# A graph network of two layers on one core: beginning reordered, phases interleaved, and t made in the buffer of x1

## Chip, core and metric

One NeuronCore of a Trainium2 chip runs the whole kernel in one launch. The metric is the device time of that launch in microseconds, lower is better. PE is TensorE, DVE VectorE, ACT ScalarE, POOL GpSimd, SP the queue of SyncE that here only starts DMAs.

## What is computed

x has 100000 rows (nodes) of 128 float32 values; there are 25000 edges with a source, a destination (sorted) and 128 attributes. The reference, cut to what matters (`norm` is a layer norm without gamma and beta):

```python
h = maximum(norm(x), 0)
msg = relu(concat(h[src], h[dst], edge_attr) @ msg_W1 + msg_b1) @ msg_W2 + msg_b2
agg = segment_sum(msg, dst)
upd = relu(concat(h, agg) @ upd_W1 + upd_b1) @ upd_W2 + upd_b2
x1  = x + norm(h + upd) * gamma + beta
h1  = maximum(norm(x1), 0)
m   = relu(concat(h1[src], edge_attr) @ W1a + b1a) @ W1b + b1b
agg = segment_sum(m, dst) / maximum(count(dst), 1)
out = x1 + relu(concat(h1, agg, u[0]) @ W2a + b2a) @ W2b + b2b
```

## The kernel before

**Tiling.** Nodes go in 98 pairs of 1024 rows (NP = 98), a row of 128 values per tile column block; edges in 49 groups of 512 (EG = 49). All is float32. The node part computes every node as if no edge ended in it; the rows of destination nodes are computed once more in the edge part, which overwrites them in out.

**First phase.** A loop over steps s from -4 to 102 stands in the program of each engine; each engine runs its own list in order, and semaphores couple them. In step s the kernel begins pair s+1 (transpose of normalised x, product with upd_W1, product with upd_W2), makes `t = h + upd` of pair s on DVE (L835) from psD, runs the affine of the layer norm of pair s-1 (L699, L707; first `t` in place, then from `t` into `n_x1`), adds x to it by a DMA that accumulates (L973), stores x1 (L285), and takes pair s-2 and s-3 through the second layer's node part (products with W2a and W2b, L463 to L474 and L410 to L421), whose output add is L819. Two steps share one edge group k = s // 2: its transposes into psU in the even step (L441), message and update products in the odd one (L408, L450 to L453), its scan (segmented sum) on DVE in the next even step (L804), its `o_ps` product (L399) after it, and its own layer norm (t at L867, stats one step on, affine at L811), so that x1 of destination rows is stored as edge rows (L295).

**Norms.** Stats of a step's tiles of all kinds go into one batch: `bn_stats` (L672), five small instructions (`variances`), a root on ACT (L574), reciprocal and shift on DVE (`invert`), and then ACT normalises tile by tile (L531).

**Lists.** `lists_first`, `lists_second`, `lists_third` on DVE make the edge lists, counts and folded weights in steps -2 and -1; rcount (a reciprocal of 49 x 512) is the last of them (L760), and `bias_split` follows in step 0. SP stores what they make in steps -1 to 2 and waits for it there.

**Second phase.** For i from -4 to 51: gathers of x1 rows by source (POOL, L1015), loads of the edge rows, attributes and lists (SP), stats and normalising on DVE (L898), transposes, product with W1a, W1b, scan, product with W2a, W2b, and a scatter of finished rows into out (L1027). Ahead of it every engine calls `first_phase_done` (L188 to L193): all outputs and all edge rows made and all of x1, out and edge rows stored. So no engine begins the second phase before the last store of the first has landed.

**What sets the order around the change.** Everything is in the order written; PSUM is four tensors of two banks (psT, psU, psV, psD) that both phases share, and the second phase lays its buffers over the first phase's `room` tiles. SP's queue issues in order too: L295 of the last edge group stands behind the store of the last output pair (L291).

Of the kernel before, what the change touches and what calls it, by code (L numbers as in the profile page):

```python
# [28 lines left out]
def build(nc, x, edge_attr_T, src_cols, dst_cols, next_cols, dst_rows, prev_rows,  # L29
# [5 lines left out]
    assert D == P and NP > 12 and EG >= 8  # L35
# [10 lines left out]
    with ctx:  # L46
# [14 lines left out]
        eps = sb("eps", [P, 1])  # L61
# [47 lines left out]
        n_xn, n_t, n_x1n, n_out = take(2), take(2), take(2), take(2)  # L109
# [9 lines left out]
        def row_room(k, dt=F32):  # L119
# [5 lines left out]
        samer, count, through, count2, ones_r, zeros_r, count3, rcount = (  # L125
            half[k][0:EG, :] for k in (v_half, v_half + 1, v_half + 2, v_half + 3,
                                       v_half + 4, v_half + 5, v_half + 6, v_half + 7))
# [3 lines left out]
        b_taken = [0]  # L131

        def take_half(n):
            b_taken[0] += n
            return half[b_taken[0] - n:b_taken[0]]

        b_xs, b_xd, b_xb, b_new = take_half(4), take_half(4), take_half(4), take_half(4)
        b_xsn, b_xdn, b_attrT, b_sT, b_dT = take_half(2), take_half(2), take_half(2), take_half(2), take_half(2)
        b_mT, b_uT = [take_half(2), take_half(2)], [take_half(2), take_half(2)]
        b_zT, b_sum, b_agg, b_same, b_rcount = take_half(2), take_half(2), take_half(2), take_half(2), take_half(2)  # L140
# [47 lines left out]
        def first_phase_done(eng):  # L188
            eng.wait_ge(N["out"], NP)
            eng.wait_ge(A["new"], EG)  # L190
            all_landed(eng, n_x1_stored, NP)
            all_landed(eng, n_out_stored, NP)
            all_landed(eng, a_stored, EG)  # L193
# [4 lines left out]
        def edge(e):  # L198
            return 0 <= e < EG
# [21 lines left out]
        def _(sp):  # L221
# [4 lines left out]

            sp.dma_start(dstc[:, :, :], dst_cols).then_inc(lists_in, 16)
# [3 lines left out]
            load_x(1)  # L231
            sp.dma_start(dstr, dst_rows).then_inc(rows_in, 16)
            sp.dma_start(prevr, prev_rows).then_inc(rows_in, 16)
            sp.dma_start(bias_rest[:, 0, :], free_rows[2:3, :]).then_inc(bias_in, 16)
            

            for s in range(FIRST, END):
# [6 lines left out]
                if s == 0:  # L244
                    sp.wait_ge(W["dve"], 8)
                    for r in range(6):
                        sp.dma_start(msg_upd_rows[r:r + 1, :], msg_upd_parts[:, r % 3, :]).then_inc(W["rows_in"], 16)
# [23 lines left out]
                if s % 2 == 0 and edge(e):  # L271
                    if edge(e - 1):
                        sp.wait_ge(A["sum"], e - 1 + 1)
# [798 lines left out]
```

## Time and profile before

| | us |
|---|---|
| median of three runs | 2338.78 (2334.18 to 2339.32) |
| profiled execution, time | 2340.09 |
| profiled execution, span | 2338.3 |
| PE busy | 2209.0 |
| DVE busy | 1950.4 |
| POOL busy | 1877.9 |
| ACT busy | 1607.0 |

The busy time of PE contains its modelled ends. The span holds a beginning in which engines wait for one another, a steady first phase, a hole at the change of phase, a steady second phase and a tail. A row of the timeline gives start, duration, engine, line, operation, output and input; brackets give the idle time before it and what ended it.

### The profile page before, as it was taken

Reading aid. Unit: us, or ns where it says so; the run is one execution under the profiler, and the core shown is the slowest. Engines: PE = TensorE matmul, PEld = TensorE weight load, DVE = VectorE, ACT = ScalarE, POOL = GpSimd, SP = SyncE. Lnnn points to the kernel's source line nnn. Section 1 sums busy time; section 2 is a strip of 40 time slices with the busy share of each in tenths; the row PEclk is TensorE's granted clock in tenths of the full one; section 3 lists DMA queues with packets and bytes.
Section 4 is the critical chain, followed back from the end, with each engine's and each line's share of the span. In section 5 each row is a group of like instructions: output and inputs, shape, how many; then the busy total and the mean of one; then the engine's idle time right before and its main releaser. Section 6 shows DMA issues by size and latency. Waiting matters only on the chain.

```text
span 2338.3 us, 38040 instructions
## 1 busy us (share of the span) xinstructions
PE 2209.0 (94%) x11138; PEld 1446.2 (62%) x11138; DVE 1950.4 (83%) x7314; ACT 1607.0 (69%) x3092; POOL 1877.9 (80%) x1527
## 2 busy tenths in 40 slices
PE   3899999999999999999999999999968999999997
PEld 2566666666666666666666666666644555555554
DVE  7899999999999999999999999999847677677663
ACT  3688888888888888888888888888833433334332
POOL 5788888888888888888888888888627888888876
PEclk8999999999999999999999999999989999999999
DMA  5546555564655556465555646555444444444441
GB/s 147 142 135 175 165 157 159 163 182 142 175 164 157 159 164 183 140 175 163 157 159 163 183 139 176 163 158 150 126 132 125 140 132 132 134 140 132 133 132 55
DMA packets 185564, 351.16 MB, mean 150 GB/s; under 512 B 37833, under 2 KB 90839, under 8 KB 185358
## 3 DMA queue, kind: packets, MB, share of 16 engines
q1 hardware_dynamic: 131150, 245.61, 31.2%
q0 software_dynamic: 51744, 101.48, 19.9%
q8 instruction: 90, 1.47, 0.3%
q10 hardware_dynamic: 2464, 1.64, 0.2%
q14 instruction: 116, 0.95, 0.2%
HBM read 220.91 MB, written 129.25 MB: 150 GB/s over the span
## 4 chain that ended last, share of the span: by engine, by line
PE 81%; POOL 9%; issue 5%; DVE 2%; ACT 1%; DMA 1%; POOLq 0%; SPq 0%; ACTq 0%; DVEq 0%
PE psD L353 17%; PE psU L331 16%; PE psV L331 16%; PE psT L326 8%; PE psD L344 8%; POOL out L931 4%; POOL room L927 4%; PE psD L331 3%; PE psD L350 3%; PE psU L326 2%; PE psV L451 2%; PE psU L344 2%; PE psV L452 2%; PE psV L344 2%; PE psV L450 1%
## 5 line engine op out<-in xcount | busy, mean ns | idle before, releaser
L531 ACT ACTIVATE room<-room,an_shift,an_rstd 128x128 f32<-128x128 f32 x1568 | 623.1, 483 | 10.1 <-DVE an_shift L691 7.0
L672 DVE BATCH_NORM_STATS2 an_stats<-room 128x6 f32<-128x128 f32 x2352 | 481.4, 277 | 9.3 <-DMA room<-x 5.9
L353 PE MATMUL psD<-W2bs,room 128*128 128x128 f32 x3136 | 402.1, 281 | 0.0
L353 PEld LDWEIGHTS psD<-W2bs,room 128*128 128x128 f32 x3136 | 364.8, 191 | 44.4 <-issue 44.4
L931 POOL DMA_INDIRECT row_map_scratch<-edge_row,rowidx x196 | 294.2, 1501 | 59.7 <-issue 59.7
L326 PEld LDWEIGHTS psT<-ident,room 128*128 128x128 f32 x1960 | 230.4, 142 | 172.0 <-issue 163.4
L927 POOL DMA_INDIRECT src_row<-row_map_scratch,srcc x196 | 286.4, 1461 | 59.7 <-issue 59.7
L326 PE MATMUL psT<-ident,room 128*128 128x128 f32 x1960 | 256.3, 274 | 45.7 <-ACT room L531 25.1
L941 POOL TENSOR_TENSOR room<-room,free_b 128x1024 f32<-128x1024 f32 x98 | 232.2, 2369 | 38.1 <-DVE room L707 23.0
L521 ACT ACTIVATE room<-psT 128x1024 f32<-128x1024 f32 (+1 forms) x294 | 251.3, 873 | 11.2 <-PE psT L326 11.2
L927 POOL DMA_INDIRECT room<-x_scratch,src_row x196 | 197.0, 1005 | 75.8 <-issue 57.0
L931 POOL DMA_INDIRECT out<-room,rowidx x196 | 205.1, 1046 | 61.8 <-issue 52.6
L927 POOL DMA_INDIRECT a_room<-x,dstc x196 | 193.0, 985 | 61.7 <-issue 55.4
L927 POOL DMA_INDIRECT a_room<-x,srcc x196 | 193.2, 986 | 59.3 <-issue 59.2
L835 DVE TENSOR_TENSOR room<-room,psD 128x1024 f32<-128x1024 f32 x98 | 119.6, 1221 | 120.7 <-PE psD L344 120.7
L699 DVE SCALAR_TENSOR_TENSOR room<-room,an_mean,free_b 128x128 f32<-128x128 f32 x784 | 215.9, 346 | 1.7
L707 DVE SCALAR_TENSOR_TENSOR room<-room,an_rstd,free_b 128x128 f32<-128x128 f32 x784 | 213.7, 343 | 0.0
L522 ACT ACTIVATE room<-psV,cols 128x512 f32<-128x512 f32 x98 | 62.0, 684 | 214.6 <-PE psV L331 214.6
L344 PEld LDWEIGHTS psD<-upd_W2s,room 128*128 128x128 f32 x1568 | 189.9, 195 | 26.3 <-issue 23.5
L331 PE MATMUL psU<-room,upd_W1s 128*128 128x512 f32 x392 | 188.4, 604 | 13.9 <-ACT room L521 13.9
L344 PE MATMUL psD<-upd_W2s,room 128*128 128x128 f32 x1568 | 194.2, 278 | 1.2 <-ACT room L522 1.2
L331 PE MATMUL psV<-room,W2as 128*128 128x512 f32 x392 | 185.2, 595 | 3.1 <-ACT room L521 2.2
(118 smaller groups left out, 3943.9 us busy)
## 6 DMA issues: line engine op xcount, KB each, us to landing
room<-x SPq DMA_DIRECT2D x98, 512.0 KB
room<-x POOLq DMA_DIRECT2D x98, 512.0 KB, 6.3
x_scratch<-room SPq DMA_DIRECT2D x98, 512.0 KB, 3.4
out<-room SPq DMA_DIRECT2D x98, 512.0 KB, 4.2
a_room<-edge_attr_T SPq DMA_DIRECT2D x49, 256.0 KB, 3.5
a_same<-same_scratch SPq DMA_DIRECT2D x49, 256.0 KB, 3.2
x_scratch<-a_room SPq DMA_DIRECT2D x49, 256.0 KB, 4.6
room<-x_scratch SPq DMA_DIRECT2D x49, 256.0 KB, 3.0
```

The lines of the kernel that those rows point to most:

```text
L326: last = pe.transpose(tile(ps, j), tile(src, j), ident[:, :])
L331: last = pe.matmul(ps, weights[:, row, h * P:(h + 1) * P], part, start=(k == 0), stop=(k == len(parts) - 1))
L344: last = pe.matmul(tile(ps, j), tile(part, j), weights[:, h, :], start=(h == 0), stop=(h == len(parts) - 1))
L353: last = pe.matmul(tile(ps, j), tile(part, j), weights[:, h, :], start=False, stop=(h == len(parts) - 1 and j == first + TILES - 1))
L521: return act.activation(out_, in_, ACT.Relu)
L531: last = act.activation(tile(dst, j), tile(src, j), func, bias=an.shift[r][:, c:c + 1], scale=an.rstd[r][:, c:c + 1])
L672: last = dve.bn_stats(norms.stats[b % 2][:, first + j, :], tile(src, j))
L699: last = dve.scalar_tensor_tensor(out=tile(t, j), in0=tile(t, j), scalar=an.mean[r][:, c:c + 1], in1=gamma_b, op0=ALU.subtract, op1=ALU.mult)
L707: last = dve.scalar_tensor_tensor(out=tile(dst, j), in0=tile(t, j), scalar=an.rstd[r][:, c:c + 1], in1=beta_b, op0=ALU.mult, op1=ALU.add)
L927: pool.indirect_dma_start(out=dst, out_offset=None, in_=table, in_offset=bass.IndirectOffsetOnAxis(ap=idx, axis=0)).then_inc(semaphore, 16)
L931: pool.indirect_dma_start(out=table, in_=src, in_offset=None, out_offset=bass.IndirectOffsetOnAxis(ap=idx, axis=0), bounds_check=n_nodes - ...
L941: return pool.tensor_tensor(tiles(t), tiles(t), row.unsqueeze(1).broadcast_to([P, n, P]), ALU.add)
```

## The change

1. **Beginning.** SP issues x's first load first, the second behind the lists. ACT runs one root on constants ahead of the steps (`first_root`), so that the function table is loaded there; W1a's and W1b's loads go to the end of step -1. On DVE, `lists_first` and the stats of pair 1 come after the reciprocal and shift of batch -2, `lists_third` goes to step 0, `bias_split` to step 1, and the reciprocal of the counts is done in four parts in steps 8 to 11, in a buffer of its own. PE does `fold_first` after the first product of pair 0. POOL adds the row for pair 0 in step -1. SP's block of folded rows and counts goes from step 0 to step 1, that of the bias rows to step 2, that of rcount to step 98.
2. **t in x1's buffer.** `n_t` is gone: L835 writes t into `n_x1[p % 4]`, after waiting that this buffer's x1 (pair p-4) is stored and its output add is done; both halves of the affine work there in place.
3. **Interleaving.** `first_phase_done` is gone. The last edge group (LAST = 48) has a course of its own: its product goes to psT in step 97, its t and stats into batch 98 (one earlier than the pattern), its affine into step 99, its store in front of the last outputs. The first pieces of the second phase (`second(-2)`, `second(-1)`, and SP's `second_loads(-4..0)`) stand inside steps 99 to 101, and each engine waits only for what the buffers need. Buffers of the second phase are assigned anew to make that possible.

The core of the diff:

```diff
+            load_x(0)
             sp.dma_start(dstc[:, :, :], dst_cols).then_inc(lists_in, 16)
             sp.dma_start(srcc[:, :, :], src_cols).then_inc(lists_in, 16)
-            load_x(0)
...
+                if s == TAIL + 1:
+                    store_x1_edge(LAST - 1)
+                if s == TAIL + 2:
+                    store_x1_edge(LAST)
+                    sp.wait_ge(L["rcount_out"], 16)
+                    sp.wait_ge(N["xn"], NP)
+                    sp.wait_ge(N["zb"], NP)
+                    sp.wait_ge(A["xdn"], EG)
+                    sp.wait_ge(A["m_ps"], EG)
+                    for i in range(B_FIRST, 1):
+                        second_loads(i)
...
+                if s == TAIL + 1:
+                    pe.wait_ge(N["h1T"], NP)
+                    second(-1)
...
-            first_phase_done(pe)
             pe.wait_ge(second_w_in, 32)
-            for i in range(B_FIRST, B_END):
+            pe.wait_ge(N["v1T"], NP)
+            pe.wait_ge(N["v0T"], NP)
+            pe.wait_ge(N["out"], NP)
+            for i in range(0, B_END):
+                second(i)
...
+            act.wait_ge(const_ready, 1)
+            act.activation(first_root[:, :], eps[:, :], ACT.Sqrt, bias=eps[:, :], scale=1.0 / D)
...
-                    if pair(p - 4):
-                        dve.wait_ge(n_x1_stored[p % 4], landed(p - 4, 4))
-                        dve.wait_ge(N["out"], p - 4 + 1)
-                    affine(p, T, PAIR_TILES, n_t[p % 2], n_x1[p % 4], N["z"], 2 * (p + 1), N["zb"])
+                    affine(p, T, PAIR_TILES, n_x1[p % 4], n_x1[p % 4], N["z"], 2 * (p + 1), N["zb"])
...
+                    if pair(p - 4):
+                        dve.wait_ge(n_x1_stored[p % 4], landed(p - 4, 4))
+                        dve.wait_ge(N["out"], p - 4 + 1)
-                    dve.tensor_tensor(n_t[p % 2][:, :], n_xn[p % 2][:, :], psD[:, :], ALU.add).then_inc(N["t"], 1)
+                    dve.tensor_tensor(n_x1[p % 4][:, :], n_xn[p % 2][:, :], psD[:, :], ALU.add).then_inc(N["t"], 1)
...
-                if s == -2:
-                    lists_first()
...
+                if s == -2:
+                    lists_first()
+                    dve.wait_ge(n_x_in[1], landed(1, 4))
+                    last = stats(an, s + 1, X, PAIR_TILES, n_x[1])
...
-                if s == -1:
+                if s == TAIL + 2:
+                    second(-2)
+                    second(-1)
+                if s == 0:
                     lists_third()
-                if s == 0:
+                if s == 1:
                     bias_split()
+                if edge(s - 8) and s - 8 < RCOUNT_PARTS:
+                    part = tile(rcount, s - 8)
+                    dve.wait_ge(L["rcount"], 1)
+                    dve.reciprocal(part, part).then_inc(L["rcount"], 1)
...
             all_landed(pool, map_got, EG, TILES)
-            first_phase_done(pool)
-            pool.wait_ge(free_in, 16)
+            all_landed(pool, n_x1_stored, NP)
+            all_landed(pool, a_stored, EG)
+            pool.wait_ge(N["xn"], NP)
+            pool.wait_ge(A["xdn"], EG)
```

## Rows read from the trace of the kernel before

**Rows 1.** The page's 40 slices, busy tenths of PE.

```profile
PE   3899999999999999999999999999968999999997
```

**Rows 2.** Table of stretches: busy of each engine, clock, DMA share, GB/s.

```profile
30.00:40.00 10.00, 1.65 (x13) 1.10 (x12) 9.34 (x19) 0.82 (x3) 3.23 (x4) 0.70 0.05 10
```

**Rows 3.** PE's instructions that read a_counts: ns min/median/max, first and last start.

```profile
L450 PE MATMUL psV<-a_counts,msg_upd_rows x49: 371/384/385, 63.6 to 1701.7; 6*128 6x512 bf16 x49
```

**Rows 4.** Timeline of the steady first phase: start, duration, instruction, [idle before].

```profile
1005.68 1.06 PE L326 MATMUL psU<-ident,a_room 128*128 128x128 f32 x8 [0.78 <-issue]
...
1025.48 0.34 SPq L285 DMA_DIRECT2D x_scratch<-room  x1
...
1026.66 1.22 DVE L835 TENSOR_TENSOR room<-room,psD 128x1024 f32<-128x1024 f32 x1 [1.08 <-PE psD L344]
```

**Rows 5.** Timeline of the beginning, 0 to 60 us.

```profile
7.42 1.64 DVE L672 BATCH_NORM_STATS2 an_stats<-room 128x6 f32<-128x128 f32 x8 [5.95 <-DMA room<-x]
...
9.88 1.28 ACT L574 ACT_TABLE_LOAD   x1 [9.88 <-DVE an_sumsq L686]
...
15.73 0.35 DVE L689 RECIPROCAL an_rstd<-an_sd 128x36 f32<-128x36 f32 x1
...
17.39 1.65 DVE L672 BATCH_NORM_STATS2 an_stats<-a_room 128x6 f32<-128x128 f32 x8 [1.08 <-DMA a_room<-x,srcc]
...
30.42 0.29 DVE L740 COPY msg_upd_W<-psV 128x128 f32<-128x128 f32 x1 [4.15 <-PE psV L375]
...
34.42 3.35 DVE L760 RECIPROCAL room<-room 49x512 f32<-49x512 f32 x1
...
37.69 1.15 DVE L835 TENSOR_TENSOR room<-room,psD 128x1024 f32<-128x1024 f32 x1
...
43.23 0.41 DVE L766 CAST bias_parts<-bias_rest 1x512 bf16<-1x512 f32 x1
...
45.09 2.17 DVE L699 SCALAR_TENSOR_TENSOR room<-room,an_mean,free_b 128x128 f32<-128x128 f32 x8
...
52.15 1.22 DVE L835 TENSOR_TENSOR room<-room,psD 128x1024 f32<-128x1024 f32 x1 [1.23 <-PE psD L344]
```

**Rows 6.** DMA issues by line: count, KB each, median us to landing.

```profile
x_scratch<-room SPq DMA_DIRECT2D x98, 512.0 KB, 3.4
...
srcc<-src_cols SPq DMA_DIRECT2D x1, 98.0 KB, 2.6
nextc<-next_cols SPq DMA_DIRECT2D x1, 98.0 KB, 5.7
```

**Rows 7.** Timeline of the change of phase, 1710 to 1776 us.

```profile
1710.58 3.19 ACT L531 ACTIVATE room<-room,an_shift,an_rstd 128x128 f32<-128x128 f32 x8 [0.68 <-DVE an_shift L691]
...
1723.32 1.14 DVE L707 SCALAR_TENSOR_TENSOR a_room<-a_t,an_rstd,free_b 128x128 f32<-128x128 f32 x4
...
1726.01 0.69 DVE L819 TENSOR_TENSOR room<-psD,room 128x512 f32<-128x512 f32 x1 [0.95 <-PE psD L353]
...
1729.78 1.88 PE L331 MATMUL psU<-room,W2as 128*128 128x512 f32 x4
...
1738.67 0.43 SPq L295 DMA_DIRECT2D x_scratch<-a_room  x1
...
1742.81 1.05 POOL L927 DMA_INDIRECT room<-x_scratch,src_row  x1 [16.94 <-DMA x_scratch<-a_room]
...
1752.25 1.64 DVE L672 BATCH_NORM_STATS2 bn_stats<-room 128x6 f32<-128x128 f32 x8 [13.98 <-DMA room<-x_scratch,src_row]
...
1755.27 3.82 DVE L898 TENSOR_SCALAR room<-room,bn_mean,bn_rstd 128x128 f32<-128x128 f32 x8
...
1760.06 5.81 PE L331 MATMUL psV<-room,W1as 128*128 128x512 f32 x8
...
1770.47 3.70 PE L331 MATMUL psV<-room,W1as 128*128 128x512 f32 x8 [0.39 <-ACT room L521]
...
1773.37 2.16 DVE L898 TENSOR_SCALAR room<-room,bn_mean,bn_rstd 128x128 f32<-128x128 f32 x8
```

More of the change, by code:

```diff
@@ L709, in affine, with scan @@
                 last.then_inc(zb, 1)
+            def scan(e):
+                dve.wait_ge(a_same_in, landed(e))
+                dve.wait_ge(A["mT"], e + 1)
+                before = 0.0
+                if edge(e - 1):
+                    dve.wait_ge(A["sum"], e - 1 + 1)
+                    before = a_sum[(e - 1) % 2][:, GROUP - 1:GROUP]
+                if edge(e - 2):
+                    dve.wait_ge(A["u_ps"], e - 2 + 1)
+                dve.tensor_tensor_scan(a_sum[e % 2][:, :], a_same[:, :], a_mT[:, :], before, ALU.mult, ALU.add
+                                       ).then_inc(A["sum"], 1)
@@ new lines, in edge_affine, with edge_sum @@
+            def edge_affine(e):
+                dve.wait_ge(S["norms"], t_batch(e) + 3)
+                if edge(e - 2):
+                    dve.wait_ge(a_stored[e % 2], landed(e - 2, 2))
+                affine(t_batch(e), ET, TILES, a_t, a_new[e % 2], A["z"], e + 1, A["zb"])
+            def edge_sum(e, o_ps):
+                dve.wait_ge(A["o_ps"], e + 1)
+                dve.wait_ge(A["hb"], e + 1)
+                if e == LAST:
+                    dve.wait_ge(A["zb"], e)
+                dve.tensor_tensor(a_t[:, :], a_xdn[e % 2][:, :], o_ps, ALU.add).then_inc(A["t"], 1)
@@ L784, in _ @@
                 even = s % 2 == 0
+                if s == TAIL:
+                    scan(LAST)
                 p = s - 1
@@ L827, in _ @@
                 p = s - 2
-                if pair(p):
+                if pair(p) and s <= TAIL:
                     dve.wait_ge(n_x1_in[p % 4], landed(p, 4))
                     last = stats(an, s, X1, PAIR_TILES, n_x1[p % 4])
+                if s == TAIL:
+                    edge_sum(LAST, psT[:, 0:GROUP])
+                    dve.wait_ge(A["t"], EG)
+                    last = stats(an, s, ET, TILES, a_t)
                 p = s
@@ L850, in _ @@
                 p = s + 3
-                if pair(p):
+                if pair(p) and p != 1:
                     dve.wait_ge(n_x_in[p % 4], landed(p, 4))
@@ L919, in _ @@
+                if edge(s - 8) and s - 8 < RCOUNT_PARTS:
+                    part = tile(rcount, s - 8)
+                    dve.wait_ge(L["rcount"], 1)
+                    dve.reciprocal(part, part).then_inc(L["rcount"], 1)
+            for i in range(0, B_END):
+                second(i)
         @block.gpsimd
@@ L966, in _ @@
                 e = k - 2
-                if not even and edge(e):
-                    pool.wait_ge(A["zb"], e + 1)
-                    pool.tensor_tensor(a_new[e % 2][:, :], a_new[e % 2][:, :], a_xd[e % 4][:, :], ALU.add
-                                       ).then_inc(A["new"], 1)
+                if not even and edge(e) and e < LAST - 1:
+                    add_edge_x(e)
                 p = s - 1
```

557 lines of the change are left out of this document (290 added, 267 removed).

## Prediction, made before the changed kernel was run

> **What bounds the kernel now.** I read the 40 slices of the page first [rows 1]: PE's row is full but for the first slices, two slices about four fifths of the way, and the last. So the time is PE's work plus three holes. The table of stretches [rows 2] shows how deep the first is: between 30 and 40 us PE is busy 1.65 us of 10, at a granted clock of 0.70.
>
> Then the steady part. The edge update's first matmul (L450) comes once in two steps, 49 times from 63.6 to 1701.7 [rows 3], so a pair of steps lasts 1638.1/48 = 34.1 us. In it PE stalls once, 0.78 us, ahead of the edge transposes into psU, until ScalarE has emptied psU [rows 4]. VectorE waits 1.08 us for PE ahead of making t (L835) in the same view [rows 4]; it is not the bound. The change alters neither ScalarE's order in the steady steps nor PE's, so I cost the 0.78 us stall as unchanged; if ScalarE's chain should lengthen by as much, it costs 0.78 x 48 = 37 us.
>
> In the first 60 us the timeline [rows 5] shows no engine as bound but a ladder: x lands, stats, root, normalise, transposes, two products, t, stats, affine. On it VectorE works through the edge lists while the others wait. In the hole near 1740 [rows 7] everybody waits for one sequence: last node output, last edge store, its landing, gathers from x1, stats, normalise, PE.
>
> **The beginning.** (a) x's first load is issued first, at 0.75 instead of 1.66 us. Its landing ended VectorE's wait at 7.42 [rows 5]; I take 0.9 us of gain (bounds 0 and 2). (b) The root's table load, 1.28 us at 9.88, happens earlier under the weight loads, and the lists and the second pair's stats, which stand between the stats of pair 0 and its reciprocal at 15.73 [rows 5], go behind that reciprocal. The chain x landed (6.5), 8 stats and 5 small ones (2.4), root and semaphores (0.5), reciprocal and shift (0.6) gives normalising of pair 0 at about 10 us in place of 16.3.
> (c) Against this: the lists are now behind x's 512 KB. The list issued ahead of x landed in 2.6 us, the one behind it took 5.7 [rows 6]. So GpSimd's gathers start some 3.3 us later, and the stats of the first gathered edges, 17.39 before [rows 5], move to about 20.6. From there VectorE has 1.6 + 0.8 (stats, variances), 1.6 (second part of the lists), 1.6 + 0.6 (stats of pair 2, invert), so t of pair 0 is at about 26.9 instead of 37.69 [rows 5]; PE's product for it is done at 23 and the row added by GpSimd at 22.4.
> The Trainium skill (DMA: Bandwidth & Descriptors, Queues, rings and completion order) has the SP queue as one ring on each DMA engine, consumed in order, which speaks against putting 512 KB ahead of the lists; that is what the two rows show. Without that order t of pair 0 would come about 1 us sooner, as the whole sum would.
> (d) From t(0) to the first affine of pair 0 were 45.09 - 37.69 = 7.4 us, 1.9 of it the bias split at 43.23 [rows 5], which goes one step later. The third part of the lists, 4.0 us from 30.42 to 34.42 [rows 5] without its reciprocal, comes in. So affine(0) is at 26.9 + 5.5 + 4.0 = 36.4, 8.7 us early. The reciprocal, 3.35 us at 34.42 [rows 5], is split over four later steps. t(1) comes after 4.2 us of affine and 1.6 of stats, at 42.2 against 52.15 [rows 5]; PE and ScalarE get there at 41 to 42 too. Then the bias split's 1.9 us fall due, and what is left is about 8. From there on the ladder is the old one, shifted; GpSimd (row add for pair 2, waiting for pair 0's affine) is shifted with it. I take **7.7 us**; bounds 4 (lists land later still, or PE is granted the low clock of [rows 2] for longer) and 12 (lists not late, and PE with shorter holes gets its high clock back sooner).
> (e) The four parts of the reciprocal are 0.84 us each in steps 8 to 11, on VectorE, which has a wait of 1.08 us per step there [rows 4]: 0 to 3.4 us, I take 0.5.
> (f) SP's block of folded rows and counts is passed from step 0 to step 1 and no longer stands ahead of the load of pair 4; nothing on the ladder waits for what is behind it. The moved weight loads for the second phase have 1700 us.
>
> **t in x1's buffer.** The number and shape of instructions stay. What is new is that the add that makes t of pair p waits for the store of pair p-4 and its output add, a step earlier than the affine did. SP issues the store of pair 2e at 1025.48; VectorE makes t of pair 2e+2 at 1026.66, and t of 2e+4 two steps (34 us) after that [rows 4]. The store lands in 3.4 us [rows 6]: slack some 31 us. Behind the waiting instruction are that step's stats, variances and reciprocal, for which ScalarE waits, and psD, for which PE waits; with this slack nobody does. Cost 0, bounds 0 and 1 us.
>
> **The transition.** What is removed is the wait of all engines for everything. The gathers need only the last x1 and edge rows stored. The last edge group's stats now go into batch 98, whose reciprocal and shift precede the normalising at 1710.58 [rows 7], so its affine moves from 1723.32 (second half, [rows 7]) to about 1711.5 to 1713.8. One us later than the old 1710.58, because the batch waits for the edge's product, now in psT. GpSimd adds x until 1715.1, SP stores at 1715.2 instead of 1738.67 [rows 7], where it stood behind the last output. The old store led to the first gather in 1742.81 - 1738.67 = 4.1 us [rows 7], so the gather starts at 1719.4, 23.4 us early. The fourth gather lands 1752.25 - 1742.81 = 9.4 us after the first begins [rows 7]: 1728.8. VectorE is free from the output of pair 96 at 1727.7 (1726.7 before, [rows 7]). Stats to normalising took 1755.27 - 1752.25 = 3.0 us, the eight normalisings 3.82 us with gathers being issued beside them, 2.16 us for the second group [rows 7]; I take the first. So the normalised source rows are there at 1733.1, the target rows at 1735.7.
> PE's last products from h1T end at 1731.7 before [rows 7], 0.9 us later now, 1732.6. It then waits in line for the eight transposes of the second phase until 1736.1 (a hole of 2.6 us net), and behind that wait stands the last pair's 4.6 us of W2b products: 1740.7, its output add 1741.5, then the first W1a product of the second phase. At full clock that is 3.4 us until the next one starts (3.70 by the row of the second group, whose end overlaps), against 5.81 in the old first one [rows 7]; with root, relu, W1b product 1.8, transposes 0.9 and their relu (1.4 + 0.7), the second group's W1a product comes 8.2 us after the first, at 1749.7, where it was at 1770.47 [rows 7]. **Gain 20.8 us.** Bounds: 14 (gathers land 4 us later, the normalisings and PE's low clock again), 25 (gathers land in 7 us, normalisings in 2.2). The second phase itself and the tail have the same instructions: 0.
>
> **Sum.** 7.7 + 20.8 - 0.5 = 28.0 us. The profiled execution took 2340.09 us (span 2338.3 and 1.8 around it), so 2312.1; the median of the three runs, 2338.78, is 1.3 lower, and there the forecast is **2310.8**. Ends of the bounds: 12 - 0 + 25 = 37 gives 2301.8, 4 - 3.4 + 14 = 14.6 gives 2324.2; they will not all meet.
>
> **Rivals.**
> 1. The beginning gives almost nothing: the ladder is held elsewhere (late lists through GpSimd, PE at its low clock). For it: PE's clock of 0.70 in [rows 2], and GpSimd's idle of only few us after 49. Against it: VectorE, not GpSimd, ended the waits in [rows 5]. Gain 1 + 20.8 - 0.5 = 21.3: 2317.5.
> 2. The transition stays half open: PE stands at the transposes with pair 97's products queued behind, because the gathers, which share the DMA queues with four loads issued at 1715 to 1720, land 7 us later. Then the gain there is 13.8, in all 21: 2317.8.
> 3. Slower: t's add waits in each step. The place is VectorE's wait for the store of pair p-4. It decides when stores reach VectorE later than 31 us from the issue in [rows 4]; PE notices only when psD is held 5 us longer. Each us beyond that costs 98 us; from 0.3 us on it eats the whole gain, at 0.5 us it is 2338.78 - 28 + 49 = 2360. Stores that land in 3.4 us [rows 6] speak against it.
> 4. The steady stall grows by a half (0.58 us in each of 48 pairs of steps): the change does its work and 28 us are lost again, 2338.8. No row speaks for it; ScalarE's program there is the same.
>
> **Chances.** Forecast 0.66 (its own range 2305 to 2316), rival 1 0.13, rival 2 0.13, rival 4 0.04, rival 3 0.04. Faster by over 0.2% (4.7 us, about what a measurement of this kernel can tell) is the forecast and rivals 1 and 2: 0.92; within 0.04; slower 0.04. The range, 2302 to 2322, takes in the first three cases with their spreads and leaves out about 2 in 10 with those tails and the two others.
>
> **What the new profile would show.** Normalising of pair 0 on ScalarE near 10 us, t(0) near 27, affine(0) near 36.5, and t(1) near 42 would show the beginning right; the first gathered stats near 17.4 would show the lists not late. Period 34.1 us and stall 0.78 us unchanged show that sharing the buffer is free. The last edge store near 1715 - 8, first gather 1719 - 8, a PE hole of 2 to 4 us ahead of the second phase's first transposes and none of 19 us, and a high granted clock there show the transition right. The prediction is wrong if PE waits before psD or psU more than now in the steady part, or if the first gathers land over 12 us after they begin.

## The result, and the profile after

| | before | changed |
|---|---|---|
| median | 2338.99 (2334.18 to 2342.22, 6 runs) | 2325.67 (2321.78 to 2325.84, 6 runs) |
| profiled execution, time | 2340.09 | 2321.78 |
| profiled execution, span | 2338.3 | 2320.0 |

The ratio is 0.994, 95% interval 0.9928 to 0.9953: 13.3 us faster by the medians, where 28 were forecast; the median lies outside the range of 2302 to 2322. The profiled execution of the changed kernel is its fastest, so the two profiled spans differ by 18.3 us; the traces are compared with that sum. The 5 us between 18.3 and 13.3 are the difference between single executions and medians, and no stretch of the traces answers for them.

**Checkpoints.** One PE instruction marks the time in both kernels: the first matmul of an edge group's update (L450 before, L512 after). The first row is the one that answers to [rows 3]; the second is the same group in the stretch from 80 to 240 us, so its first start is that of the second edge group.

```profile
L512 PE MATMUL psV<-a_counts,msg_upd_rows x49: 384/384/581, 53.3 to 1703.3; 6*128 6x512 bf16 x49
...
L512 PE MATMUL psV<-a_counts,msg_upd_rows x5: 384/384/385, 92.6 to 235.8; 6*128 6x512 bf16 x5
```

The same row of the kernel before, in the same stretch:

```profile
L450 PE MATMUL psV<-a_counts,msg_upd_rows x5: 384/384/384, 102.3 to 238.6; 6*128 6x512 bf16 x5
```

| stretch | before | changed | gain |
|---|---|---|---|
| start to second edge group | 102.3 | 92.6 | 9.7 |
| second to last edge group | 1701.7 - 102.3 = 1599.4 | 1703.3 - 92.6 = 1610.7 | -11.3 |
| last edge group to the end | 2338.3 - 1701.7 = 636.6 | 2320.0 - 1703.3 = 616.7 | 19.9 |

The three add up to 18.3. So the beginning and the transition gave 29.6 us, where 28.5 were forecast, and 11.3 us were lost in a part that the forecast had at 0.5.

**The beginning** (the rows answer to [rows 5]): timeline of the changed kernel, 0 to 60 us.

```profile
4.82 1.65 DVE L724 BATCH_NORM_STATS2 an_stats<-room 128x6 f32<-128x128 f32 x8 [3.34 <-DMA room<-x]
6.01 1.11 POOL L1012 DMA_INDIRECT a_room<-x,dstc  x1 [4.53 <-DMA srcc<-src_cols]
...
8.23 3.19 ACT L566 ACTIVATE room<-room,an_shift,an_rstd 128x128 f32<-128x128 f32 x8 [0.68 <-DVE an_shift L743]
...
17.67 1.65 DVE L724 BATCH_NORM_STATS2 an_stats<-a_room 128x6 f32<-128x128 f32 x8 [3.48 <-DMA a_room<-x,srcc]
...
23.49 1.22 DVE L954 TENSOR_TENSOR room<-room,psD 128x1024 f32<-128x1024 f32 x1 [0.28 <-PE psD L365]
...
33.12 2.17 DVE L751 SCALAR_TENSOR_TENSOR room<-room,an_mean,free_b 128x128 f32<-128x128 f32 x8
...
39.93 1.22 DVE L954 TENSOR_TENSOR room<-room,psD 128x1024 f32<-128x1024 f32 x1 [0.98 <-POOL room L1026]
```

The table load is at 2.23, under x's load. x landed at 4.82 instead of 7.42; normalising began at 8.23, t(0) was made at 23.49, affine(0) began at 33.12, t(1) at 39.93.

**The loss.** Tables of stretches of two steps each, a row of before and then three of after. Columns: busy of PE, PEld, DVE, ACT, POOL, granted clock, DMA share, GB/s.

```profile
194.00:228.00 34.00, 33.25 (x185) 22.79 (x184) 31.48 (x123) 28.32 (x55) 29.09 (x23) 1.00 0.57 163
```

```profile
194.00:228.00 34.00, 28.49 (x145) 19.53 (x143) 27.17 (x106) 23.99 (x45) 29.41 (x22) 0.95 0.59 144
228.00:262.00 34.00, 30.82 (x168) 21.91 (x167) 27.70 (x101) 26.09 (x52) 29.61 (x21) 0.95 0.53 139
262.00:296.00 34.00, 33.25 (x185) 22.77 (x184) 31.39 (x123) 27.72 (x54) 28.64 (x22) 1.00 0.57 162
```

Only the first two have the loss; from 262 us on PE does 33.25 us of work in 34, as before. PE, VectorE and ScalarE all lose, GpSimd does not: it is as busy as ever. PE's granted clock falls to 0.95 too. The timeline of the changed kernel there shows more:

```profile
188.46 0.94 DVE L997 RECIPROCAL row_rcount<-row_rcount 49x128 f32<-49x128 f32 x1
...
189.32 2.08 DVE L751 SCALAR_TENSOR_TENSOR room<-room,an_mean,free_b 128x128 f32<-128x128 f32 x8
189.57 6.98 POOL L1012 DMA_INDIRECT a_room<-x,dstc  x1 [0.30 <-issue]
...
195.76 1.14 DVE L759 SCALAR_TENSOR_TENSOR a_room<-a_t,an_rstd,free_b 128x128 f32<-128x128 f32 x4
...
198.18 0.99 POOL L1016 DMA_INDIRECT row_map_scratch<-edge_row,rowidx  x1 [0.30 <-issue]
...
201.76 2.36 POOL L1026 TENSOR_TENSOR room<-room,free_b 128x1024 f32<-128x1024 f32 x1
...
204.22 1.22 DVE L954 TENSOR_TENSOR room<-room,psD 128x1024 f32<-128x1024 f32 x1 [4.57 <-issue]
...
217.32 1.11 PE L347 MATMUL psU<-ident,a_room 128*128 128x128 f32 x8 [3.03 <-issue]
218.22 3.58 PE L365 MATMUL psD<-upd_W2s,room 128*128 128x128 f32 x16
```

The reader is to see four things. The part of the reciprocal (L997, 0.94 us) stands right ahead of the affine (L751, L759). An indirect DMA of GpSimd, begun beside the affine, takes 6.98 us and ends at 196.55, close to the end of VectorE's unbroken run of affine, scan and edge affine (195.76 + 1.14 = 196.90); an undisturbed one takes 0.99. Such a lengthened issue is called held here. GpSimd then has four more DMAs (the second of them is shown) and its row add (L1026) to do. The row add ends at 204.12 and t (L954) begins 0.1 us later, after VectorE has idled 4.57 us. The view puts that down to "issue", as it does with the 3.03 us of PE.

PE's clock is a second part of the loss, and it comes behind those 3.03 us of idling:

```profile
217.00:222.00 5.00, 4.68 (x25) 4.54 (x26) 2.94 (x16) 4.67 (x10) 4.68 (x4) 0.66 0.01 0
```

The granted clock is 0.66 there, and the product for the next t takes 3.58 us, where the same product of the kernel before took 1.95 (at 206.67); VectorE waits 2.06 us for it (1.05 in the kernel before, at 208.66). In the second stretch the same comes again: PE idles 3.03 us, its transposes from 255.84 on take 1.94 us instead of 1.06 and the product behind them 2.71. Together that is 3.3 us more of PE's time. Of the four delayed t's, two (204.22 and 242.75) come behind GpSimd's row add and two (221.84 and 260.32) behind such a product.

Held issues are in the kernel before too, one in each step. Timeline of before:

```profile
163.06 0.94 POOL L927 DMA_INDIRECT a_room<-x,dstc  x1 [0.30 <-issue]
...
165.62 3.69 POOL L931 DMA_INDIRECT row_map_scratch<-edge_row,rowidx  x1 [0.30 <-issue]
...
183.35 2.56 POOL L931 DMA_INDIRECT row_map_scratch<-edge_row,rowidx  x1 [0.30 <-issue]
```

They alternate, 3.69 and 2.56; in the four steps with a part of the reciprocal they take 4.65, 6.98, 4.48 and 6.24 us. That is 9.8 us more than two pairs of the old ones (12.5), near the 11.3 that are lost. How the 11.3 divide between these 9.8 and PE's 3.3, which may overlap, no run shows. GpSimd has nothing to pay the longer issues from. Its waits in the kernel before, 300 to 1600 us (38 pairs of steps):

```profile
POOL a_room L927 <- issue: 89.2, 294, 0.3
...
POOL a_room L941 <- PE psU L326: 5.9, 11, 0.5
POOL a_room L927 <- PE psT L326: 3.4, 11, 0.3
```

"issue" is 0.30 us ahead of each indirect DMA (89.2 / 294). What is left as real waiting is 5.9 + 3.4 us in 38 pairs: 0.24 us per pair of 34.0 (1599.4 / 47). The view has 1.7 us more ahead of the row add, put down to "issue"; with them it would be 0.29.

**The transition** (the rows answer to [rows 7]): timeline of the changed kernel, 1710 to 1757 us.

```profile
1713.08 1.14 DVE L751 SCALAR_TENSOR_TENSOR a_t<-a_t,an_mean,free_b 128x128 f32<-128x128 f32 x4
...
1716.77 0.37 SPq L233 DMA_DIRECT2D x_scratch<-a_room  x1
...
1720.21 1.05 POOL L1012 DMA_INDIRECT room<-x_scratch,src_row  x1 [3.47 <-issue]
...
1730.59 1.64 DVE L724 BATCH_NORM_STATS2 bn_stats<-room 128x6 f32<-128x128 f32 x8 [1.39 <-DMA room<-x_scratch,src_row]
...
1733.53 3.68 DVE L811 TENSOR_SCALAR room<-room,bn_mean,bn_rstd 128x128 f32<-128x128 f32 x8
...
1737.27 1.11 PE L347 MATMUL psT<-ident,room 128*128 128x128 f32 x4 [1.86 <-DVE room L811]
...
1738.84 3.78 PE L374 MATMUL psD<-W2bs,room 128*128 128x128 f32 x16
...
1743.09 2.46 PE L374 MATMUL psD<-W2bs,room 128*128 128x128 f32 x16
...
1746.64 3.67 PE L352 MATMUL psV<-room,W1as 128*128 128x512 f32 x8 [1.09 <-DVE room L931]
...
1754.91 2.41 PE L352 MATMUL psV<-room,W1as 128*128 128x512 f32 x5 [0.39 <-ACT room L556]
```

The hole of [rows 7] is gone but for the waits ahead of the transposes. From 1730 to 1740 the granted clock is 0.86 and from 1740 to 1750 0.80; the last pair's W2b products (L374) took 3.78 and 2.46 us.

### The profile page after: what moved, and what is told of

The parts are those of the page before. It is cut to its first block, busy times and chain, and to the rows that moved or that the text cites. A ratio compares the mean times of both kernels' runs of the same rounds, so it can differ in the third digit from the quotient of the medians.

```text
span 2320.0 us, 38024 instructions
## 1 busy us (share of the span) xinstructions
PE 2214.4 (95%) x11138; PEld 1449.9 (62%) x11138; DVE 1943.1 (84%) x7317; ACT 1608.3 (69%) x3093; POOL 1891.8 (82%) x1527
## 4 chain that ended last, share of the span: by engine, by line
PE 77%; POOL 11%; issue 7%; DVE 3%; DMA 1%; ACT 1%; POOLq 0%; SPq 0%; ACTq 0%; DVEq 0%
PE psD L374 16%; PE psV L352 15%; PE psU L352 15%; PE psT L347 8%; PE psD L365 7%; POOL out L1016 4%; POOL room L1012 4%; PE psD L352 3%; PE psD L371 3%; PE psU L347 2%; PE psV L513 2%; PE psV L365 2%; PE psU L365 2%; PE psV L514 2%; POOL a_room L1114 1%
## 5 line engine op out<-in xcount | busy, mean ns | idle before, releaser
L374 PE MATMUL psD<-W2bs,room 128*128 128x128 f32 x3136 | 404.3, 282 | 0.0
L374 PEld LDWEIGHTS psD<-W2bs,room 128*128 128x128 f32 x3136 | 366.8, 192 | 44.8 <-issue 44.8
L1012 POOL DMA_INDIRECT a_room<-x,dstc x196 | 201.1, 1026 | 63.6 <-issue 54.8
L1026 POOL TENSOR_TENSOR room<-room,free_b 128x1024 f32<-128x1024 f32 x98 | 232.6, 2373 | 22.5 <-issue 10.9
L954 DVE TENSOR_TENSOR room<-room,psD 128x1024 f32<-128x1024 f32 x98 | 119.7, 1221 | 130.1 <-PE psD L365 114.0
L751 DVE SCALAR_TENSOR_TENSOR room<-room,an_mean,free_b 128x128 f32<-128x128 f32 x784 | 214.9, 345 | 1.6
L759 DVE SCALAR_TENSOR_TENSOR room<-room,an_rstd,free_b 128x128 f32<-128x128 f32 x784 | 213.7, 343 | 0.0
```

Of the source, the lines that this page charges most:

```text
L374: last = pe.matmul(tile(ps, j), tile(part, j), weights[:, h, :], start=False, stop=(h == len(parts) - 1 and j == first + TILES - 1))
L751: last = dve.scalar_tensor_tensor(out=tile(t, j), in0=tile(t, j), scalar=an.mean[r][:, c:c + 1], in1=gamma_b, op0=ALU.subtract, op1=ALU.mult)
L759: last = dve.scalar_tensor_tensor(out=tile(dst, j), in0=tile(t, j), scalar=an.rstd[r][:, c:c + 1], in1=beta_b, op0=ALU.mult, op1=ALU.add)
L1012: pool.indirect_dma_start(out=dst, out_offset=None, in_=table, in_offset=bass.IndirectOffsetOnAxis(ap=idx, axis=0)).then_inc(semaphore, 16)
L1026: return pool.tensor_tensor(tiles(t), tiles(t), row.unsqueeze(1).broadcast_to([P, n, P]), ALU.add)
```

## The experiments

Theory A: the four parts of the reciprocal, by where they stand, hold GpSimd, and GpSimd has no slack. Rivals: their VectorE time as such costs; the shared buffer costs; the shifted start costs; VectorE and PE are late by themselves. Each run is given with the median of the kernel before on the same chip. "Second to last" is the duration between the first matmuls of the second and the last edge group's update: 1599.4 us before, 1610.7 in the changed kernel.

**Whole reciprocal in step 3.** The changed kernel with

```diff
+                if s == 3:
+                    dve.wait_ge(L["rcount"], 1)
+                    dve.reciprocal(rcount, rcount).then_inc(L["rcount"], 1)
                 p = s
                 if pair(p):
...
-                if edge(s - 8) and s - 8 < RCOUNT_PARTS:
-                    part = tile(rcount, s - 8)
-                    dve.wait_ge(L["rcount"], 1)
-                    dve.reciprocal(part, part).then_inc(L["rcount"], 1)
```

> The changed kernel with the reciprocal of the counts (3.35 us on VectorE) done whole in step 3, just ahead of VectorE's wait for PE there (4.68 us idle in the changed kernel), instead of in four parts in steps 8 to 11. Theory A (the four parts, put where VectorE's and GpSimd's steps have no slack, cost the 11.4 us that are lost between 92.6 and 274.3 us): the first update matmul of the second edge group stays within 1 us of 92.6, the last comes at 1692 instead of 1703.3, the time falls by 10 to 12 us to about 2314. Theory B (the loss comes from the new phase between VectorE and GpSimd that the reordered beginning leaves, or from t in x1's buffer): the last comes near 1703, the time stays at 2324 to 2327.

Measured 2311.91 us (2311.47 to 2312.79) beside 2336.90, ratio 0.9895 (0.988 to 0.991); second to last 1599.7. The whole loss between the edge groups is gone by moving 3.4 us of VectorE work.

**The kernel before with the four parts alone**, at the end of steps 8 to 11, in a buffer of their own and stored in step 98; nothing else of the change.

> The kernel before with one thing changed: the reciprocal of the counts is split into four parts at the ends of steps 8 to 11, in a buffer of its own, and its store goes to step 98. Theory A: 3.35 us are gained in the beginning and about 11 lost in steps 8 to 11, so the last update matmul comes at 1707 to 1711 instead of 1701.7 and the time is 5 to 9 us above before. Theory B: the last comes at about 1698.5, the time is 3 us below before.

Measured 2346.23 us, ratio 1.0043 (1.003 to 1.0057): slower than before by 9.3 us. Second to last is 1712.6 - 101.1 = 1611.5. The issue held at 180.90 took 4.72 us, and the next:

```profile
198.16 6.99 POOL L931 DMA_INDIRECT a_room<-x,dstc  x1 [0.30 <-issue]
```

The loss here is 12.1 us (1611.5 - 1599.4), so neither the shifted start nor the shared buffer is needed for it.

**t in buffers of its own again**, the rest of the change as it is; the stats and the affine read it there, and the waits for pair p-4 go back ahead of the affine:

```diff
...
-                    dve.tensor_tensor(n_x1[p % 4][:, :], n_xn[p % 2][:, :], psD[:, :], ALU.add).then_inc(N["t"], 1)
+                    dve.tensor_tensor(b_at[p % 2][:, :], n_xn[p % 2][:, :], psD[:, :], ALU.add).then_inc(N["t"], 1)
```

> The changed kernel with t back in two buffers of its own (the affine writes from there into x1's buffer, the waits for the store and for the output add of pair p-4 back ahead of the affine). Theory A and the prediction (sharing the buffer is free): same as the changed kernel within 0.2%, last update matmul within 1 us of 1703.3. Theory C (the earlier wait or the in-place halves cost something in each step): 2 us or more faster than the changed kernel.

Measured 2323.84 us, ratio 0.9947 (0.9934 to 0.9961), second to last 1611.1: no difference from the changed kernel (0.994, 1610.7) that these intervals show.

**The parts in their steps, but ahead of VectorE's wait for PE** (ahead of L954 instead of ahead of the next step's affine).

> The changed kernel with the four parts in the same steps 8 to 11, but each ahead of VectorE's wait for PE's product (1.1 us idle) instead of between the shift and the affine. If what counts is that the parts delay the affine, the scan and the edge affine on VectorE against GpSimd's DMA issues, most of the loss goes: last update matmul at 1692 to 1695, time about 2314 to 2318. If any reciprocal in those steps costs as much, or the loss is not theirs, it stays at 1703 and 2325.

Measured 2312.25 us, ratio 0.9896 (0.988 to 0.9911), second to last 1599.8. The same instructions in the same steps cost 0.4 us at most here (1599.8 against 1599.4): they lie in the wait of 1.08 us of [rows 4]. Beside the affine from 188.73 on, the held issue is no longer than in the kernel before:

```profile
191.59 3.42 POOL L1016 DMA_INDIRECT row_map_scratch<-edge_row,rowidx  x1 [0.30 <-issue]
```

**Other work in the place of the parts.** The reciprocal in step 3, and at the end of steps 8 to 11 a fill of 49x1000 elements, 0.89 us:

```diff
+                if 8 <= s < 12:
+                    dve.memset(b_at[0][0:EG, 0:1000], 0.0)
```

> The kernel of e1 (whole reciprocal in step 3) plus, at the ends of steps 8 to 11 where the four parts stood, a memset of 49 x 1000 values into a buffer that nobody uses then: about as long as a part (0.94 us) but with no SBUF input. Theory D (what costs is that the affine starts 0.9 us later, against a GpSimd that has no slack): the loss comes back, last update matmul 1700 to 1705, time 2320 to 2326. Theory P (the reciprocals themselves, which read and write SBUF, hold up GpSimd's DMA issues): no loss, 1693 and 2312.

Measured 2326.01 us beside 2337.15, ratio 0.9948 (0.9932 to 0.9963), second to last 1614.0, issues held 4.84, 7.15, 6.0 and 7.13 us. It is the place and the delay, not the reciprocal; the loss is 14.6 us, 3.3 more than with the parts.

**The same with 49x480 elements**, 0.46 us, a single execution:

> As e5 with 49 x 480 values, about 0.47 us in each of the four steps. If the loss grows in proportion to the delay, half of the loss of e5, the last update matmul at about 1698; if there is a threshold (the hold of one GpSimd DMA issue on VectorE's run of affine instructions jumps from 3.7 to 7 us), either none, 1693 to 1694, or nearly all.

Measured 2321.57 us, second to last 1610.0, issues held 4.28, 5.4, 5.45 and 5.4. Half the filling costs 10.6 us of the 14.6: more than half, so the loss does not look proportional to the delay, as far as one execution of it can tell. PE's granted clock is 0.95 and 0.90 in the two stretches, no higher than in the changed kernel.

**The last pair's W2b products between the second phase's two blocks of transposes** (with the reciprocal in step 3):

```diff
+                    if g == 0:
+                        pe.wait_ge(N["out"], NP)
...
                 if s == TAIL + 1:
                     pe.wait_ge(N["h1T"], NP)
-                    second(-1)
+                    pe.wait_ge(B["xsn"], 1)
+                    transposes(ta_ps, b_xsn[0], TILES).then_inc(B["s_ps"], 1)
+                if s == TAIL + 2:
+                    pe.wait_ge(B["xdn"], 1)
+                    transposes(tb_ps, b_xdn[0], TILES).then_inc(B["d_ps"], 1)
...
-            pe.wait_ge(N["out"], NP)
```

> The kernel of e1 with PE's order at the change of phase altered: the last pair's W2b products go between the source transposes and the destination transposes of the second phase's first group instead of behind both, and PE waits for the last output add only ahead of the first product that writes psD. In the changed kernel these products started at 1738.3, 3.0 us after the relu they need, and ran at a granted clock of 0.80 to 0.86. Expected: second-phase start 4 to 7 us earlier, time 4 to 6 us below e1, 2306 to 2308. If the gathers or VectorE set the pace there, less than 2 us.

Measured 2310.48 us, ratio 0.9887 (0.9872 to 0.9902). The first W1a product comes 40.5 us after the last edge group's update (1733.98 - 1693.5), where it was 43.3 in the changed kernel; from that update to the end are 614.8 us in place of 616.7. The 4 to 6 us below the run with the whole reciprocal in step 3 did not come: it is 1.4 us below, on another chip, and the intervals of the ratios overlap.

**The old beginning** with the new transition, the shared buffer and the whole reciprocal at the start.

> The changed kernel with the old beginning whole (SP's and ACT's order, lists, folds, bias split and the reciprocal where they were before), so only t in x1's buffer and the interleaving are left. If the parts add up and sharing the buffer is free: the second edge group's update matmul at 102.4, the last at 1701 to 1703, the rest after it 616 to 618 us, time 2317 to 2320.

Measured 2320.41 us, ratio 0.9926 (0.9912 to 0.9939), second to last 1599.6, second edge group at 103.5, last to end 615.5. The transition gives its part without the new beginning. The ratio without it is 0.9926 and with it (whole reciprocal in step 3) 0.9895, about 7 us of 2337; the beginning without the transition was not run.

**Four more, on one chip.** The changed kernel again:

> The changed kernel once more, word for word, as the measure for the three beside it. Both theories: 2321 to 2326 us, first matmul of the last edge group's update about 10.5 to 11.5 us later, counted from the second group's, than in the kernel before (1610 to 1611 instead of 1599.5), and one of GpSimd's DMA issues held for 4.5 to 7 us in each of steps 8 to 11.

Measured 2323.35 us beside 2336.26, ratio 0.9946 (0.9929 to 0.9962), second to last 1612.6.

**Affines of one tensor input**, with the parts where the change has them; gamma and beta are left out. Both halves are changed, the first in this way:

```diff
-                    last = dve.scalar_tensor_tensor(out=tile(t, j), in0=tile(t, j), scalar=an.mean[r][:, c:c + 1],
-                                                    in1=gamma_b, op0=ALU.subtract, op1=ALU.mult)
+                    last = dve.tensor_scalar(out=tile(t, j), in0=tile(t, j), scalar1=an.mean[r][:, c:c + 1],
+                                             scalar2=an.rstd[r][:, c:c + 1], op0=ALU.subtract, op1=ALU.mult)
```

> The changed kernel with its four parts of the reciprocal where they are, but both halves of every affine of the first phase as TENSOR_SCALAR instructions with one tensor as input (minus mean, times 1/sd, twice) in place of SCALAR_TENSOR_TENSOR with two; gamma and beta and the right second half are left out. Number of instructions and tile shapes are the same; such an instruction took 0.27 us in the second phase (eight in 2.16 us) as the replaced ones do. Theory A (what holds GpSimd's DMA issues is VectorE's run of instructions with two tensors in SBUF): the held issues, 2.57 and 3.69 us in the steady part and 4.5 to 7 us in steps 8 to 11, all take about 1.0 us; second to last edge group takes 1599 to 1600 us, and the time is 2308 to 2313 us. Rival (any unbroken run of VectorE holds them, or something that only coincides with it): held issues as long as now, 1610 to 1611 us, and the time 2321 to 2326. If the instructions themselves get longer beside the gathers, as eight did with 3.82 us at the change of phase, the time is above both.

Measured 2310.18 us, ratio 0.989 (0.9874 to 0.9907), second to last 1599.4. Its timeline at the place shown above:

```profile
186.34 0.94 DVE L997 RECIPROCAL row_rcount<-row_rcount 49x128 f32<-49x128 f32 x1
...
187.09 1.27 POOL L1016 DMA_INDIRECT row_map_scratch<-edge_row,rowidx  x1 [0.30 <-issue]
187.20 2.03 DVE L751 TENSOR_SCALAR room<-room,an_mean,an_rstd 128x128 f32<-128x128 f32 x8
...
191.24 1.27 DVE L772 TENSOR_TENSOR_SCAN a_room<-a_same,a_room 128x512 f32<-128x512 f32 x1
191.26 2.10 POOL L1016 DMA_INDIRECT row_map_scratch<-edge_row,rowidx  x1 [0.30 <-issue]
```

The reciprocal is there, VectorE's run is as long, and the issues beside the affine take 1.0 to 1.3 us; the one that is still held, 2.10 us, stands beside the scan, which has two tensors of SBUF as inputs. So it is VectorE's run of two-input affines that holds the issues. The run changes the operation together with the number of inputs; that the inputs count, and not the operation, rests on the row of the scan. In the steady part GpSimd now waits, 300 to 1600 us:

```profile
POOL room L1026 <- issue: 58.1, 38, 1.6
POOL a_room L1026 <- PE psU L347: 50.9, 38, 1.4
...
POOL room L1026 <- DVE room L759: 33.1, 38, 1.0
```

That is (58.1 + 50.9 + 33.1) / 38 = 3.7 us of slack per pair of steps, and the pair still takes 1599.4 / 47 = 34.0 us, as in the kernel before. GpSimd does not set that period; with the holds its load stands just under it. The Trainium skill (SBUF — State Buffer, Who interferes with whom) says that a VectorE instruction with two inputs in SBUF contends with a GpSimd instruction that reads SBUF, and that one with a single SBUF input outside the two-port modes does not. By that rule, with issues that take their row numbers (dstc, srcc, rowidx) from SBUF, the traces agree. The same section infers that a `tensor_tensor` leaves GpSimd's descriptor generation, its part in a DMA, alone; the scan's 2.10 us and the 6.98 us beside the affines speak against carrying that over to these indirect DMAs, and the measurement decides.

**Less work for GpSimd**, everything else as in the changed kernel; the row is left out for seven of the eight tiles of pairs 8 to 12:

```diff
-                    add_row(n_xn[p % 2], upd_b2_b, PAIR_TILES).then_inc(N["hb"], 1)
+                    add_row(n_xn[p % 2], upd_b2_b, 1 if 8 <= p < 13 else PAIR_TILES).then_inc(N["hb"], 1)
```

> The changed kernel with GpSimd's row add (0.30 us a tile) for pairs 8 to 12 done for one tile of the eight; the bias in the other seven is left out. That is about 2.1 us less for GpSimd in each of the five steps that have the parts of the reciprocal or follow them; VectorE's, ScalarE's and PE's programs are unchanged. Theory A (the parts cost because they hold GpSimd, which has no slack): issues are still held 4.5 to 7 us, but the loss between second and last edge group falls from 11.4 to 0 to 4 us, and the time to 2310 to 2316. Rival B (the parts cost because VectorE and PE are late by them, with GpSimd a bystander): 10.5 to 11.5 us stay lost, 2321 to 2326.

Measured 2311.29 us (2310.84 to 2315.92), ratio 0.99 (0.9884 to 0.9917), second to last 1695.1 - 93.6 = 1601.5. Held as long as ever, and nearly nothing lost:

```profile
189.12 7.44 POOL L1016 DMA_INDIRECT row_map_scratch<-edge_row,rowidx  x1 [0.30 <-issue]
...
200.44 0.48 POOL L1026 TENSOR_TENSOR room<-room,free_b 128x128 f32<-128x128 f32 x1
```

So GpSimd carries the loss: 1.9 us less of its work in a step (2.36 to 0.48), in five steps 9.4 us, gives back 1612.6 - 1601.5 = 11.1 beside the changed kernel on the same chip, and 9.2 beside its first profiled execution. PE's granted clock is 1.00 in both stretches here: without the hole the low clock does not come either. Rival B falls.

**The last pair's W2b products ahead of both blocks of transposes** (with the reciprocal in step 3)**:**

> The changed kernel with the whole reciprocal in step 3 (as the run that gave 2311.9 us), and PE doing the last pair's eight W2b products ahead of both blocks of transposes of the second phase, instead of behind them (or between them, as in the run that gave 2310.5). The source transposes then wait only for VectorE's normalising, and no product stands between them and the second block. If the order of this block is what the hole costs: first W1a product 1 to 2 us earlier than in the run without the change, 2309.5 to 2311. If what ends the hole is the landing of the gathers and the normalising behind it, the same first product within 0.5 us of the run with the products between them, and 2310 to 2311.

Measured 2307.40 us (2306.28 to 2308.4), ratio 0.9879 (0.9862 to 0.9895). Timeline of its transition:

```profile
1723.83 2.05 PE L374 MATMUL psD<-W2bs,room 128*128 128x128 f32 x16
...
1728.01 1.04 PE L347 MATMUL psT<-ident,room 128*128 128x128 f32 x8
...
1729.53 3.67 PE L352 MATMUL psV<-room,W1as 128*128 128x512 f32 x8 [0.48 <-ACT room L560]
```

The products run in 2.05 us each (the second at 1726.12), at a granted clock of 1.00, the transposes wait no more, and the first W1a product comes 38.3 us after the last edge group's update (1729.53 - 1691.2), 2.2 sooner than with the products between. To the end it is 613.8 us, only 1.0 less: the rest is given back in the second phase, where PE's waits for VectorE's add of the output rows, from 1775 us on, are 4.8 us, and 2.6 with the products between. The intervals of the two orders overlap, so between them the timing does not decide. This is the fastest version here: 28.9 us under the kernel before, 16.0 under the changed one on the same chip.

## Why the prediction was wrong, point by point

**Beginning, 7.7 forecast, 9.7 measured, within its bounds.** Step (a) was 1.7 us too small and outside its own bounds of 0 and 2: x's stats moved from 7.42 to 4.82, by 2.6, and not by 0.9, now that x's load is ahead of the two lists. Step (b) had normalising at 10; with that 1.7 it was 8.23. Step (c) had the right row but the wrong size. The list behind x's 512 KB did come later: GpSimd's first gather began at 6.01, and before it was here:

```profile
4.10 1.10 POOL L927 DMA_INDIRECT a_room<-x,dstc  x1 [2.62 <-DMA srcc<-src_cols]
```

That is 1.9 us and not 3.3, and of it only 0.3 reached the first gathered stats (17.67 against 17.39, forecast 20.6). That the queue's order makes the later transfer late is what the row shows; I took nearly the whole difference of the rows of 2.6 and 5.7 us [rows 6] for it. The "about 1 us" that the prediction gives for the other case comes from no row. From there (d) followed: t(0) 23.49, affine(0) 33.12, t(1) 39.93, each 2 to 3.5 us sooner than forecast; of the 12.2 us gained at t(1), 2.5 were given back by the second edge group. So the total came out near the forecast partly by luck. The first rival, a beginning that gives almost nothing, is out by the checkpoint and by the run with the old beginning.

**Step (e) failed.** It had the four parts "on VectorE, which has a wait of 1.08 us per step there": 0.5 us, at most 3.4. They cost 11.3. Four things were missed. The wait of 1.08 us lies ahead of t, while the parts stand between shift and affine, on the other side of that step's run; moved into the wait they cost next to nothing (1599.8). The bound of 3.4 priced their own duration on one engine (0.94 us each and not 0.84); what they displaced was VectorE's run against GpSimd's row of DMA issues. GpSimd does not occur in the step at all; by its 1877.9 us of busy time in 2338 it looks idle by a fifth, but the page does not count the 0.30 us ahead of each indirect DMA as busy. And a hole of PE was not priced with the low clock behind it, 3.3 us more in two places. GpSimd's view of waits shows 0.24 us of real slack per pair, and a row of its DMA issues of 2.56 and 3.69 us beside 0.94 stood in the trace. The fourth rival had the size of such a loss (28 us in all steps) but put it on ScalarE's chain; it was not that, as the period outside these steps is 34.0 us, as in the kernel before (the 34.1 of the prediction takes in the beginning). None of the signs by which the prediction would be wrong pointed at these steps.

**t in x1's buffer: right.** Step (f) was not tested by itself. The run with t in buffers of its own is the same within the intervals. The third rival, the add that waits for the store, does not occur; VectorE's wait ahead of t and PE's stall of [rows 4] are 1.14 and 0.75 us in the steady part of the changed kernel:

```profile
1028.26 1.22 DVE L954 TENSOR_TENSOR room<-room,psD 128x1024 f32<-128x1024 f32 x1 [1.14 <-PE psD L365]
```

```profile
1007.28 1.06 PE L347 MATMUL psU<-ident,a_room 128*128 128x128 f32 x8 [0.75 <-issue]
```

**Transition, 20.8 forecast, 19.9 measured, partly by luck.** All of it is later by 1.6 us, as the last edge group's update is (1703.3 against 1701.7). Less that, the affine came at 1711.5 (forecast 1711.5), the store at 1715.2 (1715.2), the first gather at 1718.6 (1719.4), the stats behind the fourth landing at 1729.0 (1728.8), normalising at 1731.9 for 3.68 us. The end was off: the last pair's W2b products ended at 1743.9 instead of 1740.7. Of these 3.2 us, 1.6 are their own duration, 3.78 and 2.46 us at the clock of the hole instead of 4.6 in all; the rest is that they began at 1737.2 instead of 1736.1, and the bias product between them. The first W1a product began at 1745.0 instead of 1741.5. The second followed 8.3 us on (8.2). The second rival's place, PE at the transposes with products behind them, is where the last 2 to 3 us lie; its reason, late gathers, was not there.

At the place of the forecast, the second group's W1a product, the gain is therefore 17.2 us: 1770.47 - 1701.7 = 68.8 us after the last edge group's update before, 1754.91 - 1703.3 = 51.6 in the changed kernel. The other 2.7 us came later, in the second phase, which the forecast had at 0. PE's waits there, from 1775 us on, in the kernel before and in the changed one:

```profile
PE psU L344 <- DVE room L916: 5.0, 3, 3.0
```

```profile
PE psU L365 <- DVE room L829: 2.9, 4, 1.8
```

L916 and L829 are the add that makes the output rows. These are 2.1 of the 2.7 us; why PE waits less for it is not shown.

**Sum.** Without the parts' loss the time would have lain in the range: 28.5 us were forecast without step (e), and the run with the whole reciprocal in step 3 gives 25.0 by the medians (2336.90 - 2311.91) and 27.9 by the profiled spans (2338.3 - 2310.4). Most of the 3.5 us is thus that the profiled execution of the kernel before lies above the medians of that kernel. The rest is not settled: the second edge group's update lay between 91.6 and 94.6 us in the runs with the new beginning.

What stays open is what starts a hold. In the rows of before shown above two issues pass beside the run's first 2 us before the third is held; behind a part of the reciprocal the first one begun beside the affine is held at once, and nearly to the run's end. No run separates the state of GpSimd's issues from the run's start, so that half the delay costs 10.6 of 14.6 us is told only as measured; PE's low clock behind each hole may have a share in it.

## What to carry to other kernels

An engine's busy share is not its load. Before work is moved or put between two instructions, read the view of waits of each other engine and take off the gaps that every DMA issue has; an engine whose real waiting is under a per cent is a second bound, and a delay of 0.9 us on another engine cost nearly 3 here. Small leftovers belong directly ahead of a wait for another engine's result, not ahead of a run that others depend on, and a single issue that takes three times its usual duration is a row to price before the forecast.

## What the runs showed of the hardware

Indirect DMA issues of GpSimd took 0.95 to 1.0 us by themselves and up to 7.44 beside VectorE's affines with two SBUF tensors; with affines of one tensor, of the same duration, they took 1.0 to 1.3, and 2.10 beside a scan. Without the holds GpSimd's waiting rose from 0.24 to 3.7 us per pair of steps at the same period, so the holds take some 3.5 us of it and cost nothing until VectorE's run is displaced. A gap of 0.30 us stands ahead of each such DMA. Behind 3.03 us without work PE was granted a clock of 0.66 over the next 5 us, and a product of 1.95 us took 3.58. And a normalising of eight tiles with TENSOR_SCALAR took 3.68 us in the transition where the second group of [rows 7] took 2.16. GpSimd's DMA issues beside it are not shown to be the reason: the affines of one tensor took 2.03 us beside such issues.
